# Routed experts by token lists, with both neighbouring normalisations and the shared part in one block

## What was changed

The row of slots in DRAM is gone. The kernel stores the normalised rows once, in token order, with 16 weights behind each row. For every expert it makes a list of its first 128 tokens on the chip: the experts of each token are marked, summed over the tiles in four doubling steps, repeated eightfold for all 128 partitions, and counted up by TensorE (32 matmuls of 128x128x128); VectorE then looks up the position of each rank in the 2048 running counts, and one matmul puts the lists in place. One indirect gather per expert fetches its 128 rows, and one indirect scatter that adds (into one of two arrays of sums in DRAM, in turn) stores its weighted outputs. The weight is applied in the copy out of PSUM. The expert loop is turned: the transpose of expert e + 2 and the inner part of e + 1 are issued ahead of the outer part of e. Both normalisations and the shared part are in the same block; the logits follow each pair of transposed tiles. The two arrays of sums are read back by ordinary DMAs, added by GpSimd, and added to y by VectorE, a quarter of the tokens at a time ahead of that quarter's statistics. FeedForward is split into inner and outer parts; both users of it now issue the next chunk's first inner tile ahead of the outer part of the chunk before (in the shared part, for chunks 2 and 3).

```diff
-SLOTS = 4
+SLOTS = 6
...
+XW = H + E
+REP = P // E
+LISTED = CAP // REP
...
+        XT, EO, GU = banks[4], banks[5], banks[0:2]
+        COUNT, LOGITS = banks[6:8], banks[7]
+        ff = FeedForward(m, "sh_", c.xnT, sg, su, sd, I_S, c.y,
+                         [banks[4], banks[5], banks[0], banks[1], banks[2], banks[3], banks[6], banks[7]])
+        n1 = Normaliser(m, c, "n1_", c.y, banks[0:4])
+        n2 = Normaliser(m, c, "n2_", c.y, banks[0:4])
...
+            for a in range(2):
+                for i in range(4):
+                    rows = sums_dram[a][512 * i:512 * i + 512, :].rearrange("(p n) h -> p n h", p=P)
+                    sp.dma_start(rows, zero[:, :, :]).then_inc(s["zeroed"], 16)
+                sp.dma_start(sums_dram[a][TOK:TOK + 1, :], zero[0:1, 0, :]).then_inc(s["zeroed"], 16)
...
+            for q in range(QUARTERS):
+                sp.wait_ge(n1.xn_ready, QT * (q + 1))
+                sp.dma_start(rows_dram[q * QT * P:(q + 1) * QT * P, 0:H].rearrange("(n p) h -> p n h", p=P),
+                             c.xn[:, q * QT:(q + 1) * QT, :]).then_inc(s["rows_stored"], 16)
+            sp.wait_ge(s["weighed"], 6)
+            sp.dma_start(rows_dram[0:TOK, H:XW].rearrange("(n p) e -> p n e", p=P), share[:, :, :])\
+                .then_inc(s["shares_stored"], 16)
+            for e in range(SLOTS - 2, E):
+                load(e, e % SLOTS)
+            for a in range(2):
+                sp.wait_ge(summed[a], 16 * E // 2)
+            for q in range(QUARTERS):
+                wait(sp, s["added"], q - 1)
+                for a in range(2):
+                    rows = sums_dram[a][q * QT * P:(q + 1) * QT * P, :].rearrange("(n p) h -> p n h", p=P)
+                    sp.dma_start(yl[:, a, q % 2, :, :], rows).then_inc(sums_loaded[q % 2], 16)
...
+            g.memset(zero[:, :, :], 0.0).then_inc(s["zero_ready"], 1)
+            n1.gpsimd(nc, pool)
...
+            def gather(e, u):
+                wait(pool, s["outer_copied"], e - SLOTS + 1)
+                g.indirect_dma_start(out=xe[:, u, :], out_offset=None, in_=rows_dram,
+                                     in_offset=bass.IndirectOffsetOnAxis(ap=token_i[:, e:e + 1], axis=0))\
+                    .then_inc(rows_loaded[u], 16)
+
+            def scatter(e, a):
+                pool.wait_ge(s["outer_copied"], e + 1)
+                wait(pool, summed[a], 16 * (e // 2))
+                g.indirect_dma_start(out=sums_dram[a], out_offset=bass.IndirectOffsetOnAxis(ap=token_i[:, e:e + 1], axis=0),
+                                     in_=eo[:, e % 4, :], in_offset=None, bounds_check=TOK - 1, oob_is_err=False,
+                                     compute_op=ALU.add)\
+                    .then_inc(summed[a], 16)
...
+            pool.wait_ge(s["listed"], 1)
+            for e in range(SLOTS):
+                gather(e, e)
+            for e in range(E):
+                scatter(e, e % 2)
+                if e + SLOTS < E:
+                    gather(e + SLOTS, e % SLOTS)
+
+            def add_both(q):
+                pool.wait_ge(sums_loaded[q % 2], 32 * (q // 2 + 1))
+                both = yl[:, 0, q % 2, :, :]
+                g.tensor_tensor(both, both, yl[:, 1, q % 2, :, :], ALU.add).then_inc(s["both_added"], 1)
+
+            n2.gpsimd(nc, pool, add_both)
...
+            def count(j):
+                pe.wait_ge(s["repeated"], 4 + j + 1)
+                wait(pe, s["counts_copied"], j - 1)
+                for t in range(4 * j, 4 * j + 4):
+                    to = COUNT[j % 2][:, (t % 4) * P:(t % 4 + 1) * P]
+                    mm(to, repeated[0][:, t, :], count_up[:, :], start=True, stop=False)
+                    ins = mm(to, repeated[1][:, t, :], c.ones[:, :], start=False, stop=True)
+                ins.then_inc(s["counted"], 1)
...
+            pe.wait_ge(s["gate_loaded"], 16)
+            n1.tensor(nc, pe, logits)
             pe.wait_ge(s["shared_loaded"], 16 * (2 + NS))
...
-            pe.wait_ge(ff.out_copied, 4)
+            for i in range(NS):
+                ff.tensor_inner(nc, pe, 0, i)
+            pe.wait_ge(s["tables"], TABLES)
+            for j in range(4):
+                count(j)
+            pe.wait_ge(s["counts_copied"], 4)
+            ff.tensor_outer(nc, pe, 0)
+            ff.tensor_inner(nc, pe, 1, 0)
+            ff.tensor_inner(nc, pe, 1, 1)
+            pe.wait_ge(ff.out_copied, 2)
+            pe.wait_ge(s["spread_done"], 1)
+            mm(COUNT[1][:, 0:E], spread[:, :, :].rearrange("p r j -> p (r j)"), which[:, :], start=True, stop=True).then_inc(s["placed"], 1)
+            ff.tensor_inner(nc, pe, 1, 2)
+            pe.wait_ge(ff.hid_done, 5)
             turn(0, 0)
+            turn(1, 1)
...
+            pe.wait_ge(s["listed"], 1)
+            ff.tensor_outer(nc, pe, 1)
+            for e in range(E):
+                if e + 2 < E:
+                    turn(e + 2, (e + 2) % SLOTS)
+                if e + 1 < E:
+                    inner(e + 1, (e + 1) % SLOTS)
+                outer(e, e % SLOTS)
             pe.wait_ge(s["outer_copied"], E)
-            ff.tensor(nc, pe, 2)
...
+            for ch in (2, 3):
+                for i in range(NS):
+                    ff.tensor_inner(nc, pe, ch, i)
+                    if ch == 3 and i == 0:
+                        ff.tensor_outer(nc, pe, 2)
+            ff.tensor_outer(nc, pe, 3)
+            n2.tensor(nc, pe)
 
...
+                if e >= 4:
+                    act.wait_ge(summed[e % 2], 16 * (e // 2 - 1))
+                f(eo[:, e % 4, :], EO[:, 0:H], ACT.Copy, scale=xe[:, u, H + e:H + e + 1])\
+                    .then_inc(s["outer_copied"], 1)
...
+            def repeat(i, of, j):
+                tiles = slice(4 * j, 4 * j + 4)
+                f(repeated[i][:, tiles, :].rearrange("p t (r e) -> p t r e", r=REP),
+                  of[:, tiles, None, :].to_broadcast([P, 4, REP, E]), ACT.Copy).then_inc(s["repeated"], 1)
...
+            act.wait_ge(s["masked"], 1)
+            for j in range(4):
+                repeat(0, own, j)
+            act.wait_ge(s["prefix"], 4)
+            for j in range(4):
+                repeat(1, sums[0][:, 8:8 + NT, :], j)
+            for j in range(4):
+                act.wait_ge(s["counted"], j + 1)
+                f(counts[:, j * 512:(j + 1) * 512], COUNT[j % 2][:, :], ACT.Copy).then_inc(s["counts_copied"], 1)
...
+            for e in range(E):
+                if e + 2 < E:
+                    copy_turned(e + 2)
+                if e + 1 < E:
+                    tanh(e + 1)
+                copy_outer(e, e % SLOTS)
...
+            nc.vector.tensor_reduce(own[:, :, :], hot[:, :, :, :].rearrange("p k t e -> p t e k"),
+                                    AX.X, ALU.add).then_inc(s["masked"], 1)
+            vec.wait_ge(s["masked"], 1)
+            done(nc.vector.tensor_copy(mask, own[:, :, :]))
...
+                to, of, by = sums[(i + 1) % 2], sums[i % 2], 1 << i
+                tt(to[:, 8:8 + NT, :], of[:, 8:8 + NT, :], of[:, 8 - by:8 + NT - by, :], ALU.add)\
+                    .then_inc(s["prefix"], 1)
+                vec.wait_ge(s["prefix"], i + 1)
...
+            for i in range(NS):
+                ff.vector_inner(nc, vec, 0, i)
+            vec.wait_ge(s["counts_copied"], 4)
+            ts(valid[:, :], wanted[:, :], -0.75, counts[:, TOK - 1:TOK], ALU.add, ALU.is_lt).then_inc(s["found_done"], 1)
+            for i in range(LISTED // 8):
+                nc.vector.max_index(found[:, 8 * i:8 * i + 8], wanted[:, 8 * i:8 * i + 8], counts[:, :])\
+                    .then_inc(s["found_done"], 1)
+            vec.wait_ge(s["found_done"], 1 + LISTED // 8)
...
+            tt(spread[:, :, :], token[:, None, :].to_broadcast([P, REP, LISTED]),
+               member[:, :, None].to_broadcast([P, REP, LISTED]), ALU.mult).then_inc(s["spread_done"], 1)
+            vec.wait_ge(s["placed"], 1)
+            ts(token_i[:, :], COUNT[1][:, 0:E], float(TOK), None, ALU.add).then_inc(s["listed"], 1)
+            for i in range(NS):
+                ff.vector_inner(nc, vec, 1, i)
...
+            for e in range(E):
+                gate(e, e % 2)
+            for ch in (2, 3):
+                for i in range(NS):
+                    ff.vector_inner(nc, vec, ch, i)
+
+            def add_experts(q):
+                vec.wait_ge(ff.out_copied, 2 * (q + 1))
+                vec.wait_ge(s["both_added"], q + 1)
+                rows = c.y[:, q * QT:(q + 1) * QT, :]
+                tt(rows, rows, yl[:, 0, q % 2, :, :], ALU.add).then_inc(s["added"], 1)
+                vec.wait_ge(s["added"], q + 1)
+
+            n2.vector(nc, vec, add_experts)
...
+                for i in range(NI):
+                    ff.tensor_inner(nc, pe, ch, i)
+                    if ch and i == 0:
+                        ff.tensor_outer(nc, pe, ch - 1)
+            ff.tensor_outer(nc, pe, NCH - 1)
...
-    normalise(nc, c, "n1_", c.y)
-    experts(nc, c, *(a[n] for n in "gate_w w_gate w_up w_down sw_gate sw_up sw_down".split()),
```

(145 more changed lines are left out.)

389 lines of the change are left out of this document (225 added, 164 removed).

## The program it belongs to

```python
x = x + ln(L0_attn(ln(x)))        # delta rule
x = x + ln(L0_ffn(ln(x)))         # experts and shared part: the change
x = x + ln(L1_attn(ln(x)))        # softmax attention
x = x + ln(L1_ffn(ln(x)))         # table feed-forward, inner width 688

# L0_ffn: T = 2048, H = 256, E = 16, K = 4, I = 176, IS = 352, CAP = 128
scores = softmax(x @ gate_w.T)
topk_w, topk_i = top_k(scores, K);  topk_w /= topk_w.sum(-1) + 1e-20
order = argsort(topk_i.reshape(-1));  se = topk_i.reshape(-1)[order]
rank = arange(T * K) - starts[se];  tok = order // K
slot = where(rank < CAP, rank, CAP)          # later tokens are dropped
buf = full((E, CAP + 1), T).at[se, slot].set(tok)[:, :CAP]
wbuf = zeros((E, CAP + 1)).at[se, slot].set(topk_w.reshape(-1)[order])[:, :CAP]
xg = xpad[buf]                               # (E, CAP, H)
mid = silu(xg @ w_gate) * (xg @ w_up)        # by expert, inner width 176
eout = (mid @ w_down) * wbuf[..., None]
y = zeros((T + 1, H)).at[buf.reshape(-1)].add(eout.reshape(-1, H))[:T]
return y + silu(x @ sw_gate) * (x @ sw_up) @ sw_down
```

## The kernel as it stood

| what | value |
|---|---|
| time, median of three runs | 3415.46 us (3412.58 to 3425.48) |
| the profiled execution's own time | 3436.2 us |
| its span in the trace | 3434.5 us |
| PE, DVE, ACT, POOL busy | 85%, 70%, 48%, 42% of the span |
| software DMA queue | 6144 packets, 10.52 MB |
| mean granted TensorE clock | 0.921 of full speed |

### Its profile

How to read it: one execution, slowest core, us unless ns; L and a number is a source line. 1 busy time by engine, 2 the same in 40 slices (tenths; PEclk the granted TensorE clock), 3 DMA queues, 4 the chain that set the end, 5 groups by cost and what they waited for, 6 DMA issues and landing times. The chain is left out here.

```text
span 3434.5 us, 68001 instructions
## 1 busy us (share of the span) xinstructions
PE 2927.1 (85%) x21496; PEld 2367.9 (69%) x21496; DVE 2419.3 (70%) x6209; ACT 1637.9 (48%) x4874; POOL 1438.4 (42%) x1799
## 2 busy tenths in 40 slices
PE   5399999999999999999999999564814899999697
PEld 3287888888888788888887788443502778778543
DVE  4477878878788788787787777520135999999723
ACT  3165666666565565565665566400103444444411
POOL 1564555555565565564564552243251212222200
PEclk9699999999999999999999999766856999999798
DMA  4545535545535545535545543022370010000000
GB/s 143 109 98 102 106 90 106 102 91 103 104 89 104 107 85 105 105 87 108 101 88 107 93 83 79 11 88 67 86 70 29 16 31 12 31 29 17 4 0 25
DMA packets 490107, 258.31 MB, mean 75 GB/s; under 512 B 274090, under 2 KB 476705, under 8 KB 489138
## 3 DMA queue, kind: packets, MB, share of 16 engines
q1 hardware_dynamic: 480786, 234.67, 32.4%
q0 software_dynamic: 6144, 10.52, 2.5%
q10 hardware_dynamic: 2880, 9.44, 0.7%
HBM read 190.02 MB, written 62.39 MB: 73 GB/s over the span
## 5 line engine op out<-in xcount | busy, mean ns | idle before, releaser
L1062 DVE SCALAR_TENSOR_TENSOR cv<-dx,cwj,cv 128x255 f32<-128x255 f32 (+2 forms) x384 | 183.8, 479 | 228.6 <-ACT cv L884 197.4
L1076 DVE SCALAR_TENSOR_TENSOR cv<-dx,cwj,cv 128x255 f32<-128x255 f32 (+2 forms) x768 | 320.3, 472 | 0.0
L1290 POOL TENSOR_TENSOR rs<-orr,mhalf 128x4 f32<-128x4 f32 x128 | 130.2, 1017 | 451.8 <-DVE orr L1136 451.8
L2084 POOL TENSOR_TENSOR qk<-mc,ms 128x512 f32<-128x512 f32 (+1 forms) x96 | 114.9, 1197 | 485.8 <-DVE ms L2153 485.8
L1284 POOL TENSOR_TENSOR grow<-grow,cut 128x512 f32<-128x512 f32 x128 | 162.8, 1272 | 340.1 <-DMA grow<-decay_rows 340.1
L662 PE MATMUL dx<-wz,xnT 128*128 128x256 f32 x1024 | 276.4, 392 | 0.0
L1334 POOL TENSOR_TENSOR Lb<-Lb,prod 128x30 f32<-128x30 f32 (+14 forms) x480 | 251.7, 524 | 37.6
L650 PE MATMUL dx<-xnT,wqv 128*128 128x256 f32 x1024 | 255.1, 392 | 0.0
L1331 POOL TENSOR_TENSOR prod<-Lb 128x30 f32<-128x30 f32 (+14 forms) x480 | 239.1, 498 | 35.8 <-DMA Lb<-diagonal_blocks 5.4
L725 PEld LDWEIGHTS dx<-wo,ogT 128*128 128x128 f32 x1024 | 195.4, 191 | 81.2 <-issue 59.8
L725 PE MATMUL dx<-wo,ogT 128*128 128x256 f32 x1024 | 243.8, 381 | 0.8 <-ACT ogT L982 0.8
(11 more groups left out here) (284 smaller groups left out, 7728.6 us busy)
## 6 DMA issues: line engine op xcount, KB each, us to landing
grow<-decay_rows SPq DMA_DIRECT2D x128, 256.0 KB, 5.7
R<-right_inverses SPq DMA_DIRECT2D x128, 256.0 KB, 7.5
T<-left_inverses SPq DMA_DIRECT2D x128, 192.0 KB, 8.3
key_rows<-s2k SPq DMA_DIRECT2D x128, 128.0 KB, 1.7
grow<-decay_rows SPq DMA_DIRECT2D x128, 128.0 KB, 8.6
kq<-key_rows SPq DMA_DIRECT2D x128, 128.0 KB, 7.8
grow<-block_decay_rows SPq DMA_DIRECT2D x128, 64.0 KB, 3.2
diagonal_blocks<-L SPq DMA_DIRECT2D x16, 512.0 KB, 5.7
```

The source lines that it names most:

```text
L1062: stt(out=cv[:, i, n + 1:S], in0=bank[:, 0:S - 1 - n], scalar=cwj[:, 0, TAPS - 2 - n:TAPS - 1 - n], in1=cv[:, i, n + 1:S], op0=ALU.mult, o ...
L1076: stt(out=cv[:, 2 + h, n + 1:S], in0=X1[:, h * S:(h + 1) * S - 1 - n], scalar=cwj[:, 2 + h, TAPS - 2 - n:TAPS - 1 - n], in1=cv[:, 2 + h, n ...
```

## Timing with the edit

Faster: a run takes 5.2% less time than it did.

| | before | after |
|---|---|---|
| time, median of four runs each | 3420.47 us (3412.58 to 3427.16) | 3241.11 us (3233.61 to 3249.04) |
| ratio to before, 95% interval | | 0.9477 (0.9441 to 0.9513) |
| the profiled execution's own time | 3436.2 us | 3236.59 us |
| its span in the trace | 3434.5 us | 3234.5 us |
| PE, DVE, ACT, POOL busy | 85%, 70%, 48%, 42% | 90%, 74%, 51%, 42% |

The account below looks back on a forecast made before the run. The prediction took waiting on indirect DMAs from n1 to n2's end as the bound. Savings of 17, 56, 8 to 15, 80 and about 6 us total about 167, hence 3250 us; it predicted 3252 us, 3225 to 3295.

Parts of the forecast that it names:

- this bound: From n1 to the end of n2 no engine is busy throughout; the stretch waits on indirect DMAs, all on the path.
- Making the lists on the chip: Start of routing to the first expert's rows: some 106 us before, estimated 50 after, saving 56.
- The expert loop: TensorE's 16 us wait for xT is hidden by the new order; otherwise bound by the same matmuls; saves 8 to 15.
- The router's logits inside the normalisation ahead of the experts (n1): Before the routing: logits move into n1, VectorE's 22.8 us wait falls to about 6, saving 17.
- Behind the experts: Last expert to n2's end: 138 us before; two shared chunks (37) and n2's last quarters (20) remain; saves 80.
- The table feed-forward at the end of the kernel: Ahead of its outer part, three waits go, about 6 us together.
- The adding scatters: Expert loop, doubtful term: at 6 us each, gather and scatter bind it at about 8 us per expert, costing some 30.
- The prediction's rival, 17 us for each adding scatter: Expert loop: 16 experts take 270 us instead of 95, kernel ends near 3430 us; chance of slower 0.02.

## Afterwards

### Why the time came out inside the forecast, and which steps missed

**The main cause of the 179 us is the number of indirect DMAs on the path.** Before, 64 scatters had to land ahead of the first expert and 64 gathers followed the last one. The kernel before with 16 of each took 3320.65 us instead of 3423.85, 103 us less (ratio 0.9692, 0.9662 to 0.9722): 51 us ahead of the experts and 54 behind them in its trace. It leaves three of each token's four choices out of the sum, and about 5 of the 54 us are their adding steps. The run cuts the rows moved as well as the number of DMAs; for the scatters it is the number that counts, as each landed 2.1 us (median) behind its issue and they were issued 1.28 us apart. The gathers landed up to 19 us behind their issue, and for them the run does not separate the number from the bytes. The prediction named this bound, and it held.

**Making the lists on the chip: forecast 50 us from the start of the routing to the first expert, measured 45.0**, against 106.6 before. Its parts were near too: 10 us to the marked experts, 18 to the last running count, 5 for the two look-ups, 7 of waiting for TensorE's shared work, 4 for the gather. (The last matmuls of shared chunk 1, 5.3 us, no longer stand ahead of the first expert; they now lie within the stretch of the experts.)

**The expert loop: this step failed.** The prediction said that the new order hides the wait for xT, that the loop is otherwise bound by the same matmuls, and that this saves 8 to 15 us. The stretch of the experts lost 37.5 us in the trace (42.8 without the 5.3 us of shared work that moved into it), and the new order alone, put into the kernel before, took 42 us off (3381.45 against 3423.85). The matmuls are the same but their clock was not: the granted clock was 0.74 in the loop before, where the inner matmuls of an expert took 2.24 and 1.79 us behind a pause of 1.2 to 1.3 us, and 1.00 after, where they take 1.18 and 1.28. TensorE's idle time ahead of the loop was not the reason: with only 16 scatters TensorE came in at full clock and lost it inside the loop, and with the new order it came in behind 52 us of standing still and had it from the second expert on. Nor does the old order alone bring the low clock back: put into the kernel after, it cost 13 us by the medians (9 by the ratios, whose intervals overlap), an expert taking 4.60 us at 1.00. What made the pause long was the store of the outputs, issued by ScalarE ahead of the copy that TensorE waits for. With that store moved to GpSimd and nothing else changed, the kernel before took 3396.66 us instead of 3422.74, and an expert from the fourth on 4.60 us instead of 6.84, at full clock. The change does both, but the two do not add up: the new order alone, with the store still on ScalarE, already brings the whole 3.0 us per expert, because TensorE then no longer waits for that copy. How the pause makes the clock fall is read from the traces only as the two going together, once a loop has run for some experts: a pause of 1.17 us or more in each expert with a clock of 0.74 to 0.77, a pause of about 0.5 us or none with 1.00.

The Trainium skill, in TensorE: Matmul & The Clock Gate, section A second HAM failure mode: psum-queue depth-cycling, describes another kernel, in which frequent short idle spells of TensorE between groups of matmuls make the clock swing between its two levels. The trace of before agrees, with 2.24 and 1.28 us for the same eight matmuls in different experts and a granted clock of 1.00 in the fourth and 0.76 from the sixth on (2386 to 2400 us).

**The router's logits inside the normalisation ahead of the experts (n1): mis-sized, 7.4 us saved instead of 17.** The prediction let VectorE's wait fall from 22.8 to 6 us; it is 15.4. The logits' matmuls take 13.9 us, run at half clock there (0.50 granted), and share TensorE with n1's transposes; from 2205 to 2222.6 us it has no gap. Overlap removed the block boundary, not the work.

**Behind the experts: mis-sized, 70.9 us saved instead of 80.** The two shared chunks took 37 us, as forecast (2336.9 to 2373.8 us). What is left of the normalisation n2 behind them was put at 20 us and takes 32.5, since three quarters wait for GpSimd's additions (3.56, 3.46 and 3.87 us, 10.9 in all), which stand between its inverse roots in program order. With this normalisation in a block of its own the kernel took 3246.47 us, against 3241.11 of the change, and the intervals of the two ratios to before overlap (0.9468 to 0.9525 and 0.9441 to 0.9513): merging it brought nothing that can be measured.

**The table feed-forward at the end of the kernel: three waits of about 6 us together were forecast to go.** The idle time ahead of its outer part fell from 8.4 to 2.1 us, which is that. But the whole stretch behind n2 is only 3.5 us shorter: the wait at the boundary behind the merged block is 16.6 us instead of 12.1, which undoes most of it. The trace ties GpSimd's part to the clearing of semaphores, 12.0 us of idle time instead of 7.5. With n2 in a block of its own both are back at 12.1 and 7.5 us; whether the larger number of semaphores of the merged block makes the difference no run tried.

**The adding scatters did not bind.** The prediction feared 8 us per expert and 30 us in all if one took 6. The loop runs at 3.85 us per expert, the pace of TensorE, and an adding scatter lands 4.0 us (median) behind its issue. With all scatters in one array, one after the other, they mostly follow each other every 4.5 to 4.9 us, the loop is 5 us longer in the trace, and the kernel takes 3245.55 us (ratio to before 0.9484, 0.9468 to 0.95, against 0.9477): the medians differ by 4 us, which is not told apart from nothing. The prediction's rival, 17 us for each adding scatter, is ruled out by the same figures. Why each waits for the one before in its array is what the Trainium skill says in DMA: Bandwidth & Descriptors, section Rules for kernel authors: an accumulating DMA reads its destination and writes it later, and another write in between is lost. No run here shows that loss.

The forecast total was close in part by luck: underestimates of about 32 us (26 in the loop, 6 at the lists) met overestimates of about 21 (logits, the part behind the experts, the end). The 103 us of the DMAs and the 42 of the loop make 145 of the 179, if they add up, which no run with both tried. The remaining 34 or so were not run by themselves. By the traces they lie in the earlier start of the routing (7.4 us), the lists being ready sooner than even 16 scatters (45.0 us from the start of the routing to the first expert against 55.6), and the shorter end (69.4 us from shared chunk 2 to the end of n2 against 86.0 with 16 gathers).

### What to carry to other kernels

Count the indirect DMAs between two stages and price them at their issue interval or landing interval, whichever is longer (here 1.28 us a scatter, 1.7 us a gather). In a loop bound by TensorE a longer pause can cost more than itself through the clock (here 0.75 us more of it cost 2.2 us per expert), so look at the granted clock of the loop's own window, and keep DMA issues off the engine whose copy TensorE waits for. Merging blocks is worth only what is not put back by the order of work inside an engine.

### What the runs showed of the hardware that was not expected

- Pauses of 1.17 to 1.3 us once per expert went with a granted clock of 0.74 to 0.77 and matmuls at half clock in part of each expert, from the sixth or seventh expert on; the two or three experts ahead of these had run at full clock with pauses of 1.03 to 1.37 us. Pauses of 0.47 to 0.53 us, in the same loop, went with 1.00 from the fourth expert on; its first three, behind 51.7 us of standing still, ran at 0.51.
- An indirect scatter that adds 128 rows of 1 KB took GpSimd 1.58 us to issue, an indirect gather 1.0. An adding scatter landed 4.0 us (median) behind its issue. With one in flight they mostly followed each other every 4.5 to 4.9 us; with two arrays they kept the pace of TensorE, 3.85 us.
- VectorE's look-up of eight values in 2048 running counts took 2.29 us.
